# Closing of a one-core transformer block: two experts chosen in two short blocks, dense and router products in parts, three dense tiles ahead of the last pair

### Which function is being tuned?

```python
h = layernorm(x) * (1 + ca) + sa
x = x + ga * attention(h)                        # rotary embedding, causal softmax, 4-bit weights
h = layernorm(x) * (1 + cb) + sb
logits = h @ W_router.T                          # 8 experts
probs = softmax(logits)
topk_probs, topk_idx = top_k(probs, 2)
topk_probs = topk_probs / sum(topk_probs)
combine = sum_k topk_probs[k] * one_hot(topk_idx[k])
adapter = einsum('nd,erd->ner', h, A) * combine[:, :, None]
out = h @ W_base.T + b_base + einsum('ner,eor->no', adapter, B) * 2.0
x = x + gb * out
```

### What does the change do?

The choice of experts works on the logits and no longer on probabilities: the largest and the second largest are found, and the two shares are 1/(1+e) and e/(1+e), with e the exponential of their difference, so ScalarE's exponential takes 4 columns and not 32. The work is cut into two tasks, top_in and top, between which other VectorE work can be placed; scratch tiles move from SBUF to PSUM (ring bank 2). The tasks router, lora and dense, of four steps each, become four tasks each. The first three dense tiles have a PSUM bank (ring bank 1) in turn ahead of the last pair: each is added to the accumulator by a new sum on VectorE, early, and their experts start a bank of their own later. The adapter product of the first half uses ring bank 2 after the spread, and no longer waits for the turned sums. The turned second layernorm uses one bank and not two, and its variance goes from GpSimd to VectorE. All priorities of the scheduler are new, so the order of instructions changes in all groups.

```diff
...
+SOON = 3
...
-        work.add("pool", 0.15, "variance", t, n, [("aggregate", t, n, 0)])
-        work.add("pool", 0.47, "deviation", t, n, [("variance", t, n, 0)])
+        work.add(*(("dve", 0.12) if n else ("pool", 0.15)), "variance", t, n, [("aggregate", t, n, 0)])
+        work.add("pool", 0.5, "deviation", t, n, [("variance", t, n, 0)])
...
-        bank = ("affine", ORDER[i - DEPTH], 1, 0) if i >= DEPTH else ("max", *HEADS[-1], 0)
+        bank = ("affine", ORDER[i - 1], 1, 0) if i else ("max", *HEADS[-1], 0)
...
-        free = [("spread_copy", HALVES[i - 1], 0, 0)] if i else [("max", *HEADS[-1], 0)]
-        table.add("pe", 2.6, "router", c, 0, h + free + [("low_ffn", KT - 1, 0, 0)])
-        table.add("act", 0.7, "logits_copy", c, 0, [("router", c, 0, 0)])
+        free = [("lora_mix", HALVES[i - 1], 0, 0)] if i else [("max", *HEADS[-1], 0)]
+        for kt in range(KT):
+            table.add("pe", 0.66, "router", c, kt, h + free + [("low_ffn", KT - 1, 0, 0)])
+        table.add("act", 0.7, "logits_copy", c, 0, [("router", c, KT - 1, 0)])
         table.add("pe", 0.3, "logits_turn", c, 0, [("logits_copy", c, 0, 0)])
-        table.add("dve", 0.4, "top_in", c, 0, [("logits_turn", c, 0, 0)] + [("mix_turn", HALVES[0], 0, 0)] * i)
+        table.add("dve", 1.8, "top_in", c, 0, [("logits_turn", c, 0, 0)])
         table.add("act", 0.3, "top_exp", c, 0, [("top_in", c, 0, 0)])
-        table.add("dve", 4.2, "top", c, 0, [("top_exp", c, 0, 0)])
+        table.add("dve", 2.3, "top", c, 0, [("top_exp", c, 0, 0)] + [("mix_turn", HALVES[0], 0, 0)] * i)
         table.add("pe", 0.45, "mix_turn", c, 0, [("top", c, 0, 0)])
         table.add("act", 0.7, "mix_copy", c, 0, [("mix_turn", c, 0, 0)])
         table.add("pe", 0.9, "spread", c, 0, [("mix_copy", c, 0, 0)])
...
-        table.add("pe", 2.6, "lora", c, 0, [("router", c, 0, 0), ("lora_mix", HALVES[0], 0, 0) if i else ("acc_turn", ORDER[-1], 0, 0)])
-        table.add("dve", 0.62, "lora_mix", c, 0, [("lora", c, 0, 0), ("spread_copy", c, 0, 0)])
+        for kt in range(KT):
+            table.add("pe", 0.66, "lora", c, kt, [("router", c, KT - 1, 0), ("acc_turn", ORDER[-1], 0, 0) if i else ("spread_copy", c, 0, 0)])
+        table.add("dve", 0.62, "lora_mix", c, 0, [("lora", c, KT - 1, 0), ("spread_copy", c, 0, 0)])
...
     for i, t in enumerate(DENSE):
-        free = ("final", DENSE[i - 4], 0, 0) if i >= 4 else ("mix_add", ORDER[-4 + i], 0, 0)
-        table.add("pe", 2.6, "dense", t, 0, [("h_low", t, 1, 0), ("low_ffn", KT - 1, 0, 0), free] + [("acc_turn", ORDER[-1], 0, 0)] * (i < 2))
-        table.add("pe", 0.65, "experts", t, 0, [("dense", t, 0, 0), ("lora_low", POS[t] // 4, 0, 0), ("b_low", 0, 0, 0)])
+        if i < SOON:
+            free = ("early", DENSE[i - 1], 0, 0) if i else ("max", *HEADS[-1], 0)
+        elif i < SOON + 4:
+            free = ("mix_add", ORDER[-4 + i - SOON], 0, 0)
+        else:
+            free = ("final", DENSE[SOON - 1], 0, 0)
+        for kt in range(KT):
+            table.add("pe", 0.66, "dense", t, kt, [("h_low", t, 1, 0), ("low_ffn", KT - 1, 0, 0), free] + [("acc_turn", ORDER[-1], 0, 0)] * (SOON <= i < SOON + 2))
+        room = [("dense", t, KT - 1, 0)]
+        if i < SOON:
+            table.add("dve", 0.6, "early", t, 0, [("dense", t, KT - 1, 0), ("bias", t, 0, 0)])
+            room = [("final", DENSE[i - 1], 0, 0) if i else ("early", DENSE[SOON - 1], 0, 0)]
+        table.add("pe", 0.65, "experts", t, 0, room + [("lora_low", POS[t] // 4, 0, 0), ("b_low", 0, 0, 0)])
         table.add("dve", 0.6, "final", t, 0, [("experts", t, 0, 0), ("bias", t, 0, 0)])
...
-NEAR, LATE, SETTLE = 0.45, 0.085, 27.4
-PREFERENCE, LEAD = 22.6, 5.8
...
+NEAR, LATE, SETTLE = 0.45, 0.085, 39
+PREFERENCE, LEAD = 30, 18.4
...
-        r_exp, r_prob, r_tmp, *r_hot = (prob_64[:, 1216 + 32 * i:1248 + 32 * i].rearrange("p (t e) -> p t e", e=E)
-                                        for i in range(5))
+        r_prob, *r_hot = (prob_64[:, 1216 + 32 * i:1248 + 32 * i].rearrange("p (t e) -> p t e", e=E) for i in range(3))
+        r_tmp, r_rest, r_second, r_share = (ring[:, 2, 32 * i:32 * i + 32].rearrange("p (t e) -> p t e", e=E) for i in range(2, 6))
+        r_ps = [ring[:, 2, 256 + REP * i:256 + REP * (i + 1)] for i in range(3)]
...
-        dense_ps = [out_ps[0], ctx_ps, *pt_ps]
-        router_ps, lora_ps_bank = ring[:, 2, :], out_ps[1]
+        dense_ps = [ring[:, 1, :]] * SOON + [out_ps[0][:, :], ctx_ps[:, :], pt_ps[0][:, :], pt_ps[1][:, :], ring[:, 1, :]]
...
-        ln_bank = [ring[:, 0, :], ring[:, 1, :]]
+        ln_bank = ring[:, 0, :]
...
                     act.wait_ge(router_in, half(a))
-                    act.activation(r_exp, r_exp, ACT.Exp).then_inc(router_exp, 1)
+                    act.activation(r_col[2], r_col[2], ACT.Exp).then_inc(router_exp, 1)
...
+            def variance(t):
+                dve.wait_ge(ln_stats, ln(t, 1))
+                dve.tensor_scalar(stats[:, t, 2:3], stats[:, t, 1:2], EPS, None, ALU.add).then_inc(ln_var, 1)
...
+            ranks = rank[:, 0:REP * E].rearrange("p (t e) -> p t e", e=E)
+
+            def first_of_largest(dst, values, largest):
+
+                routed(dve.tensor_tensor(r_tmp, values, all_experts(largest), ALU.is_equal))
+                routed(dve.tensor_tensor(r_tmp, r_tmp, ranks, ALU.mult))
+                routed(dve.tensor_reduce(r_col[1], r_tmp, AX.X, ALU.max))
+                routed(dve.tensor_tensor(dst, r_tmp, all_experts(r_col[1]), ALU.is_equal))
 
             def top_in(c):
 
                 dve.wait_ge(logits_ps, half(c))
                 logits = router_ps[:, 0:REP * E].rearrange("p (t e) -> p t e", e=E)
                 routed(dve.tensor_reduce(r_col[0], logits, AX.X, ALU.max))
-                dve.tensor_tensor(r_exp, logits, all_experts(r_col[0]), ALU.subtract).then_inc(router_in, 1)
+                first_of_largest(r_hot[0], logits, r_col[0])
+                routed(dve.scalar_tensor_tensor(r_rest, r_hot[0], -1e30, logits, ALU.mult, ALU.add))
+                routed(dve.tensor_reduce(r_ps[0], r_rest, AX.X, ALU.max))
+                dve.tensor_tensor(r_col[2], r_ps[0], r_col[0], ALU.subtract).then_inc(router_in, 1)
 
             def top_two(c):
 
+                dve.wait_ge(router_in, half(c))
+                routed(dve.tensor_reduce(r_col[0], r_rest, AX.X, ALU.max))
+                first_of_largest(r_second, r_rest, r_col[0])
                 dve.wait_ge(router_exp, half(c))
-                routed(dve.tensor_reduce(r_col[0], r_exp, AX.X, ALU.add))
-                routed(dve.reciprocal(r_col[1], r_col[0]))
+                routed(dve.tensor_scalar(r_ps[1], r_col[2], 1.0, None, ALU.add))
+                routed(dve.reciprocal(r_ps[2], r_ps[1]))
+                routed(dve.tensor_tensor(r_col[3], r_col[2], r_ps[2], ALU.mult))
+                routed(dve.tensor_tensor(r_share, r_hot[0], all_experts(r_ps[2]), ALU.mult))
+                routed(dve.tensor_tensor(r_hot[1], r_second, all_experts(r_col[3]), ALU.mult))
                 if half(c) == 2:
                     dve.wait_ge(mix_t_ps, 1)
-                routed(dve.tensor_tensor(r_prob, r_exp, all_experts(r_col[1]), ALU.mult))
-                ranks = rank[:, 0:REP * E].rearrange("p (t e) -> p t e", e=E)
-                for i in range(2):
-                    src, top = (r_prob, r_exp)[i], r_col[2 + i]
-                    routed(dve.tensor_reduce(top, src, AX.X, ALU.max))
-                    routed(dve.tensor_tensor(r_tmp, src, all_experts(top), ALU.is_equal))
-                    routed(dve.tensor_tensor(r_tmp, r_tmp, ranks, ALU.mult))
-                    routed(dve.tensor_reduce(r_col[0], r_tmp, AX.X, ALU.max))
-                    routed(dve.tensor_tensor(r_hot[i], r_tmp, all_experts(r_col[0]), ALU.is_equal))
-                    if i == 0:
-                        routed(dve.scalar_tensor_tensor(r_exp, r_hot[0], -2.0, r_prob, ALU.mult, ALU.add))
-                routed(dve.tensor_tensor(r_col[0], r_col[2], r_col[3], ALU.add))
-                routed(dve.reciprocal(r_col[1], r_col[0]))
-                for i in range(2):
-                    routed(dve.tensor_tensor(r_col[2 + i], r_col[2 + i], r_col[1], ALU.mult))
-                    routed(dve.tensor_tensor(r_hot[i], r_hot[i], all_experts(r_col[2 + i]), ALU.mult))
-                dve.tensor_tensor(r_prob, r_hot[0], r_hot[1], ALU.add).then_inc(mix_done, 1)
+                dve.tensor_tensor(r_prob, r_share, r_hot[1], ALU.add).then_inc(mix_done, 1)
 
             def lora_mix(c):
 
                 mix = mix_all[:, c * CH:(c + 1) * CH]
                 dve.wait_ge(spread_done, half(c))
                 dve.wait_ge(lora_ps, half(c))
-                dve.scalar_tensor_tensor(mix, lora_ps_bank[:, :], SCALING, mix, ALU.mult, ALU.mult).then_inc(lora_mixed, 1)
+                dve.scalar_tensor_tensor(mix, lora_bank[half(c) - 1], SCALING, mix, ALU.mult, ALU.mult).then_inc(lora_mixed, 1)
...
```

(155 more changed lines are left out.)

### Where does the old version spend its time?

The page is one execution under the profiler, slowest core; times in us unless marked ns, Lnnn a source line. Parts: engine busy times, 40 slices in busy tenths (PEclk is TensorE's granted clock), DMA queues, the critical chain, the costliest instruction groups (busy, mean ns, idle before and its releaser), DMA issues.

```text
span 1008.4 us, 17493 instructions
## 1 busy us (share of the span) xinstructions
PE 958.2 (95%) x5380; PEld 798.2 (79%) x5380; DVE 900.8 (89%) x2139; ACT 737.6 (73%) x1532; POOL 766.0 (76%) x739
## 2 busy tenths in 40 slices
PE   5899999999999999999999999999999999998698
PEld 3678877898778877888789877887789877886476
DVE  7989899989998999889998999889998999887653
ACT  3577887878777887788777887787877787778321
POOL 5776598759995799669985899579985999668630
PEclk9999999999999999999999999999999999999789
DMA  9422000020002100110002000110002001102001
GB/s 324 143 85 64 22 1 1 22 67 19 1 8 62 39 1 2 37 59 12 1 12 73 23 1 1 54 53 1 1 22 64 1 2 63 53 22 72 5 32 53
DMA packets 20877, 39.73 MB, mean 39 GB/s; under 512 B 3240, under 2 KB 6704, under 8 KB 20784
## 3 DMA queue, kind: packets, MB, share of 16 engines
q1 hardware_dynamic: 20784, 38.60, 12.2%
HBM read 36.50 MB, written 2.10 MB: 38 GB/s over the span
## 4 chain that ended last, share of the span: by engine, by line
PE 42%; POOL 34%; DVE 12%; issue 7%; ACT 4%; DMA 0%; POOLq 0%; SPq 0%; DVEq 0%; ACTq 0%
POOL acc L1000 10%; PE bank L1716 7%; POOL proj_f L966 6%; POOL proj_f L962 6%; POOL q_lo L955 5%; PE bank L1581 5%; PE bank L1583 4%; PE bank L1582 4%; PE ring L1700 4%; PE ring L1702 4%; PE ring L1701 4%; POOL prob L1007 3%; DVE prob L1447 2%; PE ring L1677 2%; PE bank L1739 2%
## 5 line engine op out<-in xcount | busy, mean ns | idle before, releaser
L1007 POOL TENSOR_SCALAR prob<-prob,inv_sum 128x1024 f32<-128x1024 f32 (+7 forms) x256 | 191.9, 757 | 141.5 <-DVE inv_sum L1408 138.4
L1159 ACT ACTIVATE prob<-prob,neg_max 128x1024 f32<-128x1024 f32 (+7 forms) x256 | 197.5, 774 | 52.3 <-DVE neg_max L1447 52.1
L1454 DVE TENSOR_TENSOR pt_lo<-bank,pt_hi 128x512 fp32r<-128x512 f32 x288 | 196.7, 683 | 16.2 <-ACT pt_hi L1056 14.7
L1056 ACT ACTIVATE pt_hi<-bank 128x512 fp32r<-128x512 f32 x288 | 170.9, 597 | 50.0 <-PE bank L1716 45.3
L1716 PE MATMUL bank<-ident,prob 128*128 128x128 f32 x1152 | 172.0, 274 | 5.7 <-POOL prob L1007 2.2
L1716 PEld LDWEIGHTS bank<-ident,prob 128*128 128x128 f32 x1152 | 137.8, 140 | 43.2 <-DVE pt_lo L1454 10.0
L1447 DVE CUSTOM_DVE_ANT_0 prob<-ring,mask 128x512 f32<-128x512 f32 (+5 forms) x256 | 133.7, 533 | 15.1 <-PE ring L1702 13.0
L1677 PE MATMUL ring<-h_hi,w_hi 128*128 128x512 f32 x336 | 140.5, 418 | 7.0 <-DVE w_f L1383 4.1
L1700 PE MATMUL ring<-k_hi,q_hi 128*128 128x512 f32 (+5 forms) x384 | 142.2, 370 | 1.5 <-DVE neg_max L1447 1.0
L1739 PE MATMUL bank<-ctx_hi,wo_codes 128*128 128x256 f32 x512 | 136.1, 294 | 5.2 <-DVE ctx_lo L1459 2.4
L1677 PE MATMUL ring<-h_lo,w_hi 128*128 128x512 f32 x336 | 132.3, 394 | 0.0
(11 more groups left out here) (181 smaller groups left out, 2173.1 us busy)
## 6 DMA issues: line engine op xcount, KB each, us to landing
w_int<-in_qkv_w SPq DMA_DIRECT2D x28, 384.0 KB, 3.0
w_int<-in_o_w SPq DMA_DIRECT2D x32, 256.0 KB, 2.6
acc<-in_mod_t SPq DMA_DIRECT2D x12, 512.0 KB, 7.0
prob<-in_hid SPq DMA_DIRECT2D x4, 512.0 KB, 5.4
out_x<-acc SPq DMA_DIRECT2D x8, 256.0 KB, 2.0
prob<-in_first_s SPq DMA_DIRECT2D x5, 256.0 KB, 8.5
cos_s<-in_hid SPq DMA_DIRECT2D x4, 256.0 KB, 2.7
sin_s<-in_hid SPq DMA_DIRECT2D x4, 256.0 KB, 3.5
```

Source lines behind the costliest of these rows:

```text
L1007: ins = pool.tensor_scalar(probs(t, g), probs(t, g), inv_sum[:, u:u + 1], 1.0, ALU.mult, ALU.mult)
L1159: ins = act.activation(probs(t, h + i), probs(t, h + i), ACT.Exp, bias=neg_max[:, u:u + 1], scale=-1.0, accum_out=row_sum[:, u:u + 1])
L1454: dve.tensor_tensor(pt_lo[:, u, :], pt_ps[u][:, :], f32(pt_hi[:, u, :]), ALU.subtract).then_inc(pt_lo_done, 1)
```

### How fast was the old version?

| | |
|---|---|
| time, median of 3 runs | 1013.2 us (1012.6 to 1015.57) |
| profiled execution, its own time | 1010.18 us |
| its span in the profile | 1008.4 us |
| TensorE (PE) busy | 958.2 us, 95% of the span |
| VectorE (DVE) busy | 900.8 us, 89% |
| ScalarE (ACT) busy | 737.6 us, 73% |
| GpSimd (POOL) busy | 766.0 us, 76% |
| mean granted TensorE clock | 0.99 |

### What was expected?

The prediction took the closing to stall first on VectorE, then run out on TensorE. Of 10 us of work moved into the hole, with 2.0 us of sums added, it counted 8.7 us gained: 1004.5 us, range 997 to 1012.

### Did it help?

Faster: a run takes 2.4% less time than it did.

The changed kernel takes 989.4 us as the median of four runs (984.77 to 990.6) against 1012.9 us before. The ratio is 0.976, with a 95% interval from 0.9725 to 0.9794: 23.5 us faster, where 8.7 us were forecast.

A forecast was written before the change was run, and what follows sets the result against it.

The forecast's parts named there:

- the hole in the closing: After the last scores: TensorE does nothing from 945 to 950 while VectorE's choice of experts delays ctx_lo; 10 us of work can fill it.
- of the 10 us I count 8.7 as gained: Closing, TensorE: three dense tiles and the first half's adapter product move from the full stretch into the hole, gaining 8.7 us.
- three new sums of 2.0 us: Added cost in the closing: three sums of 0.68 us each, 2.0 us.
- 2.5 us a tile: TensorE in the closing: 24 products fill 5.00 us, so a dense tile's 12 cost about 2.5 us.
- the clock of 0.50: TensorE in the closing, from 955 to 960: works at a granted 0.50, the 1.2 GHz level.
- perhaps 4.5 us earlier: VectorE in the closing: ctx_lo fits between the choice's blocks, perhaps 4.5 us earlier than 951.82.
- about 19 operations at some 0.2 us: VectorE in the closing: the choice of experts shrinks to this, with its scratch in PSUM.
- The other side: All eight groups: reordering by new priorities costs more than the closing gives; 1.5 us a group makes about 1017 us; slower 0.08.

### Why was the prediction wrong?

**Where the time went.** The kernel became 23.5 us faster (1012.9 to 989.4), not 8.7. The main cause is that TensorE no longer stops and slows down in the closing: from the last group's first scores to the end it stood for 19.5 us and lost 5.8 us to the lower clock level, and now stands for 7.4 us and loses none, with the same 141.6 us of work. That is 17.9 of the 25.5 us between the two traces. The second cause was left out of the forecast: the new priorities shorten groups 0 to 6 by 6.2 us, 776.3 to 770.1.

**That the change would help through the hole in the closing: right.** The forecast saw that VectorE's choice of experts held up the last pair of query tiles and that TensorE stood meanwhile. In the changed kernel TensorE is busy for all of the time in which VectorE chooses. The forecast told the hole by ctx_lo, the low part of the last pair's attention result, which waited on VectorE behind the choice. But the stand, 7.55 us, ends at another product that comes first in TensorE's order, the turn of the experts' shares, and that waits for the choice's last operation. The same stand of about 7.4 us is there when the old kernel gets the new priorities alone; it is gone with the new tasks under the old priorities, and 1.5 us with the three early tiles put back behind the last pair.

**The term that failed: "of the 10 us I count 8.7 as gained".** It priced the hole by the work that is moved into it (three dense tiles and one adapter product). The 8.7 does not follow from the terms named beside it: 10 us less the three new sums of 2.0 us is 8.0. Nor is the work 10 us: the window from which 2.5 us a tile was read counts two products that lie only partly in it, and at the 0.227 us from one product to the next that the trace shows, the four blocks of twelve are 10.9 us. Above all, the hole cost more than that work. TensorE's idle time in the closing fell by 12.2 us (of it 10.8 between the last scores and the last output share), and 5.8 us more came back because the products behind the hole no longer run at 1.2 GHz. The forecast had shown the clock of 0.50 and gave it no term; and it gave the groups, 6.2 us, none.

With the three tiles put back behind the last pair in the changed kernel, and the closing scheduled anew for it, the kernel took 996.4 us, 7 us more than the changed kernel (2.6 to 12 by the intervals). The scheduler then also moved the choice and the second half's router, so it is not shown that all of it is the tiles' own. In that run the lower clock is back, at 4.6 us, with 4.8 us more of idle time. So filling the hole keeps the clock up as well, and a closing about 8 us shorter than before remains without it.

**ctx_lo "perhaps 4.5 us earlier", between the blocks of the choice: too small.** It came ahead of both blocks and 20.7 us earlier (951.82 to 931.16). Of that, 14.2 us are its input, ctx_hi, which itself starts earlier (944.75 to 930.53; 7.65 us of it because the whole last group begins earlier), and the rest is the wait that vanished. But by itself the place gave nothing: in the old kernel with ctx_lo put first the time did not change (ratio 1.0004), since the choice then stopped the pair's sums and the turn of the shares still waited 6.34 us for it. In the changed kernel with the choice put first again, and the other orders kept but for what this needs, it took 991.4 us, 2 us more by the medians and not resolved.

**The choice "about 19 operations at some 0.2 us": right.** It has 19 and took 4.2 us, against 9.0 before. With its scratch back in SBUF single operations took up to 1.22 us, and the kernel 991.4 us: the contention is real, its price of 2 us is within the spread of the runs. Cutting the products into parts is not told apart from nothing either (990.6 us with whole products).

**The other side, "new priorities cost more there than the closing gives": the wrong way for the groups.** Each of the second to sixth groups takes 109.6 to 110.0 us and not 111.1 to 111.3; the first gains as much, and the seventh takes 2.1 us longer. In the old kernel the new priorities alone gave the same 6.2 to 6.4 us in the groups, and lost up to 5.4 us of it again in the closing: 1008.9 us, and 1007.2 us once a wait of GpSimd for a load was moved out of the way. The changed kernel with the old priorities took 1005.5 us. The new tasks alone give 0.78% and the new order alone 0.51%; together they give 2.4%. So nearly half of the gain needs both. TensorE's idle time in the closing, 19.5 us before, is 21.2 with the new order alone, 14.1 with the new tasks alone and 7.4 with both. With the order alone the 7.4 us stand for the choice stays; with the tasks alone it goes, and a stand of 4.31 us for a late sum of GpSimd comes ahead of it. Why a given order makes such waits was not taken apart further.

**What stays open.** The closing's remaining 8 us or so, beside the tiles, could not be split: scratch, place of the choice and parts each cost 1 to 2 us by the medians when undone alone, which the intervals don't resolve, and they may replace each other. The earlier adapter product, the single bank of the second layernorm and its variance on VectorE were not undone by themselves. Why a middle group is 1.3 us shorter was not separated either; the traces show 0.3 us less idle time of TensorE in it, the rest is shorter busy time.

### What carries over to other kernels?

Price a hole in the bounding engine by its whole cost, idle time and the slower products behind it, and not by the work that happens to be moved into it. Read what ends the hole on that engine's own timeline: here it was the product next in its order, not the one whose input was seen waiting. When an order is made by a scheduler, a change of tasks and a change of priorities have to be judged together: here each alone gave under 0.8%, both 2.4%. An experiment that adds one dependency to such a scheduler changes other engines' orders too; edit the order lists themselves and look for new waits before reading its time.

### What did the runs show of the hardware that was not expected?

In the kernel before, TensorE stood from about 944.4 to 951.96. The granted clock was 1.00 until 947 and 0.50 from 948 to 964, although TensorE was busy for 4.79 of the 5 us from 955 to 960. Windows of one microsecond (TensorE's busy time is the first figure behind the length, its clock the third from the end):

```profile
946.00:947.00 1.00, 0.00 (x0) 0.00 (x0) 0.96 (x2) 0.00 (x0) 1.00 (x2) 1.00 0.00 0
...
948.00:949.00 1.00, 0.00 (x0) 0.00 (x0) 0.97 (x2) 0.00 (x0) 1.00 (x2) 0.50 0.00 0
...
963.00:964.00 1.00, 1.00 (x5) 0.75 (x4) 0.77 (x2) 0.00 (x0) 0.00 (x0) 0.50 0.00 0
```

The turn of the shares, four products, took 1.02 us there and 0.60 us in the changed kernel.

Much shorter stands were followed by the lower clock too, but not each time. In the changed kernel with the choice put first TensorE stood for 2.17 and 0.60 us before 939.69, and its clock was 0.50 from 941 to 947, though it was busy almost throughout. With the three tiles behind the last pair it stood for 1.35 and 1.52 us before 942.77, and the clock was 0.50 from 942 to 951. With the scratch in SBUF it stood for 1.30 and 1.23 us before 945.12, and the clock stayed at 1.00. What makes the difference is not shown.

A load can delay another engine than the one that waits for it. With the new priorities alone GpSimd waited 2.8 us for a load, and TensorE, which needed a sum of GpSimd behind it, stood for 5.19 us. With that product of GpSimd moved behind the sums TensorE stood there for 1.43 us, yet its idle time in the closing fell by only 1.1 us (22.3 to 21.2).
